# Order of the second v, the output transposes, the exponentials and the output rounding; v and output gate in halves of 256 columns

**Profiler page.** One profiled execution on the slowest core, in us unless ns is written; L12 is line 12 of the kernel. 1 busy time (PEld: TensorE's weight loads), 2 busy tenths in 40 slices (PEclk: granted clock), 3 DMA queues, 4 the chain that ended last, 5 costly groups with the idle time before them and its releaser, 6 DMA issues.

```text
span 268.4 us, 6042 instructions
## 1 busy us (share of the span) xinstructions
PE 256.6 (96%) x1996; PEld 238.7 (89%) x1996; DVE 211.9 (79%) x458; ACT 175.2 (65%) x366; POOL 112.8 (42%) x136
## 2 busy tenths in 40 slices
PE   6599999999999999999999999999999999999994
PEld 6486988989989889889899789999999999999993
DVE  4667677887787877877876967589998989999863
ACT  4377565875875785768758551487777677768641
POOL 4423243262462361421603233376565665665500
PEclk9999999999999999999999999999999999999999
DMA  4686742102103012001001002693749394850211
GB/s 126 154 329 206 210 167 43 42 0 42 43 4 61 20 29 54 0 2 39 0 2 39 0 2 63 175 355 119 235 177 319 128 364 124 304 188 11 78 43 39
DMA packets 11530, 29.08 MB, mean 108 GB/s; under 512 B 1392, under 2 KB 6000, under 8 KB 11504
## 3 DMA queue, kind: packets, MB, share of 16 engines
q1 hardware_dynamic: 10736, 26.51, 29.1%
q0 software_dynamic: 768, 2.23, 4.6%
HBM read 24.54 MB, written 4.19 MB: 107 GB/s over the span
## 4 chain that ended last, share of the span: by engine, by line
PE 45%; DVE 3%; ACT 1%; issue 1%; DVEq 0%; POOL 0%; POOLq 0%; ACTq 0%
PE bank L1031 10%; PE bank L1032 10%; PE bank L1033 10%; PE bank L1322 5%; PE bank L1323 4%; PE bank L1325 3%; PE bank L1047 1%; DVE og L775 1%; PE bank L1113 1%; PE bank L1133 1%; PE bank L1084 1%; DVE ss L766 1%; DVE qg L810 0%; PE bank L1072 0%; ACT lsig L541 0%
## 5 line engine op out<-in xcount | busy, mean ns | idle before, releaser
L483 POOL TENSOR_TENSOR e_lo<-raw,e_hi 128x512 fp32r<-128x512 f32 (+1 forms) x42 | 52.9, 1265 | 33.0 <-ACT e_hi L494 32.2
L1031 PE MATMUL bank<-x_hi,e_hi 128*128 128x256 f32 x176 | 49.3, 280 | 0.0
L1032 PE MATMUL bank<-x_lo,e_hi 128*128 128x256 f32 x176 | 49.2, 279 | 0.0
L1033 PE MATMUL bank<-x_hi,e_lo 128*128 128x256 f32 x176 | 49.2, 279 | 0.0
L494 ACT ACTIVATE e_hi<-raw 128x512 fp32r<-128x512 f32 (+2 forms) x96 | 46.9, 494 | 0.1
L494 ACT ACTIVATE o_hi<-og 128x256 fp32r<-128x256 f32 (+1 forms) x48 | 20.1, 418 | 23.3 <-DVE og L1001 23.0
L1009 DVE TENSOR_TENSOR o_lo<-og,o_hi 128x256 fp32r<-128x256 f32 x40 | 29.6, 739 | 5.0 <-ACT o_hi L494 2.9
L1031 PEld LDWEIGHTS bank<-x_hi,e_hi 128*128 128x128 f32 x176 | 33.3, 189 | 0.0
L1033 PEld LDWEIGHTS bank<-x_hi,e_lo 128*128 128x128 f32 x176 | 33.1, 188 | 0.0
L1032 PEld LDWEIGHTS bank<-x_lo,e_hi 128*128 128x128 f32 x176 | 33.0, 188 | 0.0
L980 DVE TENSOR_TENSOR e_lo<-raw,e_hi 128x256 fp32r<-128x256 f32 x42 | 31.2, 743 | 0.0
(11 more groups left out here) (126 smaller groups left out, 682.8 us busy)
## 6 DMA issues: line engine op xcount, KB each, us to landing
raw<-w SPq DMA_DIRECT2D x16, 768.0 KB, 6.1
raw<-w SPq DMA_DIRECT2D x8, 640.0 KB, 5.9
scratch<-Hres SPq DMA_DIRECT2D x16, 128.0 KB
sg<-scratch SPq DMA_DIRECT2D x8, 256.0 KB, 5.0
out<-v_sb SPq DMA_DIRECT2D x8, 256.0 KB, 4.3
raw<-w_attn SPq DMA_DIRECT2D x2, 512.0 KB, 4.9
raw<-w_attn SPq DMA_DIRECT2D x1, 528.0 KB, 3.8
raw<-w_o SPq DMA_DIRECT2D x1, 512.0 KB, 3.7
```

The source lines that it names most:

```text
L483: nc.gpsimd.tensor_tensor(e_lo[:, a:a + n], raw[1 - s][:, a:a + n], e_hi[:, a:a + n].bitcast(f32), ALU.subtract).then_inc(w13_lo_done, 1)
L1031: mm(out, wh, xh, start=k == 0, stop=False)
L1032: mm(out, wh, xl, start=False, stop=False)
L1033: last = mm(out, wl, xh, start=False, stop=k == n - 1)
```

**Timings so far.**

| | before |
|---|---|
| time, median of 3 | 270.13 us (269.88 to 270.41) |
| profiled execution | 270.18 us |
| its span | 268.4 us |
| TensorE (PE) busy | 256.6 us, 96% |
| VectorE (DVE) busy | 211.9 us, 79% |
| ScalarE (ACT) busy | 175.2 us, 65% |
| GpSimd (POOL) busy | 112.8 us, 42% |
| TensorE waiting for the gated output ahead of its transposes (L1113) | 0.8 us in 4 waits |
| start to start, matmuls of 512 columns (v, gate) | 0.229 us |
| the same, the one that starts first behind a group of float32 matmuls | 0.32 us |
| start to start, matmuls of 256 columns | 0.113 us (q, k), 0.118 us (output projection) |

**Computes.**

```python
h = base_weight.T[x] + lora_A[x] @ lora_B
n = layernorm(h)
q, k, v = n @ Wq, n @ Wk, n @ Wv              # 256, 256 and 512 columns
gk = log_sigmoid(n @ gk_w1 @ gk_w2 + gk_b2) / 16
# in chunks of 64 tokens, 4 heads:
b = cumsum(gk)
o = (q * exp(b) * scale) @ state + causal((q * exp(b) * scale) @ (k * exp(-b)).T) @ v
o = o / rms(o) * g_norm_w
g = n @ Wg                                    # 512 columns
h = h + (o * g * sigmoid(g)) @ Wo
m = layernorm(h)
out = h + (silu(m @ w1[e]) * (m @ w3[e])) @ w2[e]   # expert e by position
```

**Modification.** TensorE computes the second v before the transposes of the first gated output, except in the last step. ScalarE rounds the first transposed output after the second v copy instead of before the exponentials. VectorE makes the gated q and k before the second gated output and the first low part. v and the output gate are computed in two halves of 256 columns, so that each group of six matmuls of 512 columns becomes twelve of 256.

```diff
--- before.py
+++ after.py
@@ -608,8 +608,6 @@
                     square(bk, 1)
                 if on(fw):
                     v_copy(fw, 0)
-                if on(bk) and not late(fw):
-                    o_high(bk, 0)
                 if on(fw):
                     j = fw
                     act.wait_ge(cum_done, j + 1)
@@ -625,6 +623,8 @@
                     table_set(TABLE_SILU)
                     silu(fw, 0)
                     v_copy(fw, 1)
+                    if on(bk):
+                        o_high(bk, 0)
                     silu(fw, 1)
                     if on(bk):
                         o_high(bk, 1)
@@ -915,11 +915,10 @@
                     dve.wait_ge(rstd_done, j + 1)
                     need(dve, xt_done, j)
                     normed(xn, Hres, j, mv, rstd, xn_done)
-                    if on(bk):
-                        o_low(bk, 0)
-                        gated(bk, 1)
                     gated_qk(fw)
                     if on(bk):
+                        gated(bk, 1)
+                        o_low(bk, 0)
                         o_low(bk, 1)
                 if first_chunk(i):
                     c = i - 2
@@ -1096,7 +1095,9 @@
                 else:
                     pe.wait_ge(lrx_lo_done, j + 2)
                     need(pe, x2lo_done, j - 1)
-                split_mm(gate_bank(j, t)[:, :], tokens(t * S, S), weights(COL_G, NV)).then_inc(g_done, 1)
+                for m in range(2):
+                    last = split_mm(gate_bank(j, t)[:, m * D:(m + 1) * D], tokens(t * S, S), weights(COL_G + m * D, D))
+                last.then_inc(g_done, 1)
 
             def v_proj(j, t):
                 if isinstance(j, int) and j == 0:
@@ -1105,7 +1106,9 @@
                     need(pe, am_done, 2 * j)
                 else:
                     pe.wait_ge(v_copied, 2 * j + 1)
-                split_mm(v_ps[:, :], tokens(t * S, S), weights(COL_V, NV)).then_inc(v_done, 1)
+                for m in range(2):
+                    last = split_mm(v_ps[:, m * D:(m + 1) * D], tokens(t * S, S), weights(COL_V + m * D, D))
+                last.then_inc(v_done, 1)
 
             def o_transpose(j, t):
                 pe.wait_ge(og_done, 2 * j + t + 1)
@@ -1253,9 +1256,9 @@
                     v_proj(fw, 1)
                     o_transpose(bk, 0)
                 else:
+                    v_proj(fw, 1)
                     if on(bk):
                         o_transpose(bk, 0)
-                    v_proj(fw, 1)
                     output_gate(fw, 1)
                     if on(bk):
                         o_transpose(bk, 1)
```

**After the run.** Run time went up by 2.2%.

| | before | after |
|---|---|---|
| time, median | 270.27 us (6 runs) | 276.26 us (6 runs, 275.56 to 276.92) |
| ratio to before | | 1.022, 95% interval 1.0194 to 1.0246 |
| profiled execution | 270.18 us | 275.69 us |
| its span | 268.4 us | 273.8 us |

The kernel became 6.0 us slower. The forecast was 271.7 us with a range up to 273.1: the right direction, and about a quarter of the size.

A forecast was written before the change was run, and what follows sets the result against it. TensorE, busy 96% of the span, was taken as the bound. 0.3 us in each of six steps (+1.8) and likely +0.2 for the halves, less some for VectorE slack, gave +1.6 us: 271.7 us, range 269.6 to 273.1.

The forecast's parts named there:

- The halves are about free: On TensorE, 192 matmuls split into pairs of 256 columns cost -0.5 to +1.3 us, likely +0.2.
- The second gated output: On VectorE, done near 97.25 against 97.01 before; TensorE waits 0.45 us, starting its second output transposes about 0.2 us later.
- The first low part ends near 98.4: ScalarE's first rounding moves behind table load, SiLU and v copy, so its low part comes near 98.4.
- just as the output projection wants it, 0.1 us more: The low part comes just as TensorE's output projection wants it, adding 0.1 us in a step.
- 0.3 us more, as forecast: Loss on TensorE in each of six steps: 0.3 us, with the old stall already in the difference.
- +1.8 us in six steps: 0.3 us in each of six steps; some taken off overall for possible VectorE slack in steps not followed.
- The way to a faster kernel: Second gated output ready in most steps, 0.8 us of stalls gone, halves faster: 269.3 us; faster by over 0.2%: 0.25.

**Why the prediction was wrong.**

The main cause of the measured +6.0 us: ScalarE rounds the first transposed output only behind the exponentials, the table load, a SiLU and the copy of v. Its low part, which VectorE makes from it, therefore ends 5.8 us after the cumulative sums of its step began (3.2 before, where the rounding stood ahead of the exponentials), so late that TensorE waits for it at the start of the next step, ahead of the transposes of the normalised input: 4.1 us in six waits, none before. With the rounding alone moved directly behind the table load, the kernel took 272.13 us instead of 276.26, and the wait was gone. Most of the loss lies in the six steps from the cumulative sums of the second step to those of the last: they took 109.50 us before and 115.02 after.

Point by point:

- *The halves are about free (likely +0.2 us).* Right for the halves by themselves: they gave a ratio of 1.0006 (0.9982 to 1.0029). In the new order they add 0.35 us over the six steps (115.02 against 114.67 with the reordering alone); the medians of the two differ by 0.9 us (276.26 and 275.38).
- *The second gated output, now behind the gated q and k on VectorE, ends about 4.67 us after the cumulative sums began and delays TensorE's second output transposes by 0.2 us.* Right in kind: in the same step it ended 4.57 us after them, and the transposes came 0.14 us later than before (4.62 against 4.48 us after the sums). Before, the waits for the gated output (0.8 us) stood ahead of the first output transposes; those are gone, but 0.9 us now stand ahead of the second ones, so filling the old wait gained nothing.
- *The first low part ends near 98.4, which is 5.8 us after the sums began.* Right: it ended 5.79 us after them (101.31 against 95.52).
- *That is "just as the output projection wants it, 0.1 us more".* This is the step that failed: from the start of the second output transposes to that of the projection it was 1.70 us, and 0.97 before, so the term of 0.1 us measured 0.73. The projection is only the second to wait for the low part. In front of it TensorE transposes the next pair's normalised input, and these transposes go into the bank that holds the first output until the low part has been taken from it. TensorE would have wanted that bank about 0.5 us behind the second output transposes, as before, which is some 5.1 us after the sums. It got it at 5.94, and only then could the transposes and, 0.38 us later, the projection run. The projection started 6.32 us after the sums; before, it was 5.45 (98.03 against 92.58), and 0.3 us more, as forecast, would have been 5.75. So a step lost 0.93 us (from one start of the sums to the next, 19.48 against 18.55) and not 0.3; six steps make 5.5.
- *+1.8 us in six steps, of which something may come off through slack in the steps not followed.* There was none: each of the six steps shows the wait.
- *The way to a faster kernel: the second gated output is ready in most steps, and the halves run at 0.113 us each.* Neither happened: TensorE waited for the second gated output in four of the six steps, and the halves of v and of the gate started 0.118 us apart.

The bank accounts for the larger part of that step's error. With the transposes moved to the bank of q, so that they ran during the wait, the projection started 5.93 us after the sums: 0.48 us later than before, against 0.87 in the kernel after and 0.3 in the forecast. Of the 0.57 us by which the forecast missed in this step, the bank thus makes 0.39. The rest is a wait of the projection itself: the low part ended 5.78 us after the sums, and the projection started 0.15 us behind that end, while the forecast had it start at 5.75, ahead of its own 5.8 for the low part. Over six steps the move took off 2.36 of the 5.52 us and left 3.16 against the 1.8 forecast.

TensorE's own order is not what makes the low part late: with only that put back, the kernel took 275.74 us. That run also shows how the lateness arises. The transposes to be rounded came 1.3 us earlier, and the rounding stayed where it was, 2.6 us behind its input, while ScalarE worked on what stood ahead of it. In "PSUM — Partial Sum Buffer", Engine vs sequencer instructions, the Trainium skill calls the queues of ScalarE, VectorE and GpSimd "strict FIFO". The trace agrees, with these 2.6 us.

In "Perfetto Trace Analysis", Optimization Strategy, the Trainium skill says that the same gap repeating on the engine that should be saturated can mean that SBUF or PSUM does not suffice for the next tile. The trace agrees in part: the wait is there in each of six steps and sits on a bank, and another bank took 2.36 us off, but the rounding moved within ScalarE's queue took 3.8 us off the same six steps (111.19 against 115.02). The two overlap, since each shortens the same wait.

What stays open: with the rounding moved, the kernel is still 1.7 us slower than before. Its trace shows 1.1 us of waits for the gated output in five waits and 0.69 us between the two groups of transposes (0.50 before). Both point at VectorE's own new order: in that kernel VectorE goes from the gated q through the gated k and the second gated output to the low part without a gap, and the transposes of the normalised input start 0.14 us behind the end of the low part (98.66 and 98.80). But VectorE's order alone was not put back in any run, so its share is argued and not shown.

**What to carry to other kernels.**

When an instruction is moved down an in-order queue, list all that waits for its result, also those that wait only because they overwrite its input, in the order in which the bottleneck engine meets them. The first of them sets the deadline; here it was a transpose that reuses the bank, 0.5 us ahead of the obvious reader. When the input of an instruction lies ready while its own queue works on other things, look there first: here two instructions, a SiLU and a copy of 1 us together, stood ahead of the rounding, and moving it in front of them gave back 4.1 us, while putting back the order of the busiest engine gave nothing.

**What the runs showed of the hardware.**

Splitting rounded matmuls of 512 columns into two of 256 was almost free although each half loads its weights anew: six matmuls of 512 took 1.38 us from the first start to the next group (88.91 to 90.29 in the trace of before), twelve of 256 took 1.41 (91.80 to 93.21 in after), with the granted clock at full speed (the 2.4 GHz level) and the weight loads, 0.19 us each, running beside the matmuls. The Trainium skill ("TensorE: Matmul & The Clock Gate", Back-to-back issue gap) gives 262 cycles for an isolated matmul of 256 columns and 518 for one of 512, nearly the same for each column. The trace agrees on that proportion, with 0.118 against 0.229 us from start to start in this kernel's stream of weight loads and matmuls. By the clock of 2.4 GHz these are 283 and 550 cycles, 6 to 8% more than the page's figures.

Changing ScalarE's table cost 1.3 us and no more: in the step shown the load took 1.28 us, from 97.72, and the SiLU behind it started at 99.01.
